# Attention's loop over groups written out, and unread products on TensorE at four places of the two FFN passes

## The chip, the cores and the metric

The kernel runs on one core of one Trainium2 chip. The metric is the device time of one execution in microseconds (us); lower is better. The core's engines work side by side and meet at semaphores: TensorE (PE, with its weight loads as PEld), VectorE (DVE), ScalarE (ACT), GpSimd (POOL) and SyncE (SP), which issues most of the DMAs.

## The reference, cut to what matters

One input of 1024 tokens by 256 features goes through three residual steps.

```python
x = x + 0.5 * ffn(layernorm(x))      # first FFN pass
x = x + attention(layernorm(x))
x = x + 0.5 * ffn(layernorm(x))      # second FFN pass, same weights
```

The attention has 16 heads. The scores of a head are the sum of a 64-wide product and of a 128-wide product with rotary positions, each times a gate of its head; the mask is causal, and the heads' outputs go through `wo`.

The FFN has 16 routed experts of width 128, of which each token takes the two with the highest `logits + router_bias`, and one shared expert of width 256. An expert is `(silu(x @ Wu) * (x @ Wg)) @ Wd`.

## The kernel before, in words

The kernel is written engine by engine, with every semaphore by hand, as three blocks: `ffn_phase` (named f1 in this text), `attention_phase`, and `ffn_phase` again (f2). Tokens lie in eight tiles of 128 rows. At the end of each block the engines meet.

**One FFN pass.** DVE normalises the eight tiles (L162). PE turns each tile with two transposes against the identity (`Norm.turn`, L169). ACT copies the turned halves (L176), and DVE takes what the rounding left (L181). PE then makes the router's logits: 32 products with 32 or 16 columns each (L719, L724). The shared expert's first products follow: `up_gate(0)`, twelve products of 512 columns (L738 to L740). DVE picks each token's two experts meanwhile. `rank_tokens` (L759, L761) counts on PE, `up_gate(1)` follows, and DVE works out where each token goes. It ends in two one-hot matrices (L580), from which `invert_slots` on PE (L769, 16 products of 32 columns) makes the list of tokens for each block; DVE copies that list to `sources` (L630). GpSimd then gathers the tokens, block by block (L447). PE runs `project_down(0)` and `project_down(1)` (L750 to L752), loads 31 registers with the blocks' weight offsets, waits for the list, for DVE's adding of the shared expert (L566) and for `prod_done`, and enters the loop over the 31 blocks: `tokens_in` (two transposes, L793), `up_gate_block` (L803), `hidden_back` (L811), `down_block` (L817). After the blocks come the second half of the shared expert and, in DVE, the gathering of the blocks' results into `x`.

In f1 alone, the end of the pass also prepares the attention: DVE normalises each tile as soon as it is summed, PE turns it (`start.norm.turn`, L845), ACT and DVE copy it (L176, L181). Before the turn of tile 4 PE waits for the fourth `prod_done`, since that turn writes a bank of PSUM that `up_gate(2)` used.

**Attention.** The sixteen heads run in eight groups of two. `group(g, par, ...)` is a Python function that emits one group's work on each engine; work for the next group (its projections, rotary positions, splits of its weights) is threaded between that of the current one by a table that all engines follow. On each of the five engines group 0 is emitted once, then a loop that runs three times over a pair of groups (groups 1 to 6), then group 7. Inside the loop the group's number is a register: waits go against computed register values, and on ACT and DVE some waits (`wait_apart`) are instructions of their own followed by an increment.

```python
            group(0, 0, True, False)
            with pe.Fori(0, (GROUPS - 2) // 2) as j:
                group(2 * j + 1, 1, False, False)
                group(2 * j + 2, 0, False, False)
            group(GROUPS - 1, 1, False, True)
```

In a group PE runs scores (L1467 to L1469 into `at_S`), transposes of the probabilities (L1500), products with the values and the output projection. ACT's exponentials are L1227, and ACT copies the next weights of the projections once per group (L1292, 1024 columns).

Of the kernel before, what the change touches and what calls it, by code (L numbers as in the profile page):

```python
# [16 lines left out]
P = 128  # L17
N, D = 1024, 256
NT, KD = N // P, D // P
HALF = N // 2  # L20
# [5 lines left out]
NEXP = NSH + NE  # L26
WCOLS = 2 * KD * F + D
NB = 2 * N // P + NE - 1
W_GROUP, EARLY_GROUPS = 2, 3
HOT = NB + 1  # L30
SLOTS = 8
# [5 lines left out]
GROUPS = H // 2  # L37
# [224 lines left out]
def ffn_phase(nc, name, kept, x, xh, xl, consts, w_ffn, w_router, bias, xn_dram, y_dram, x_in, x_out, consts_in=None, start=None):  # L262
# [4 lines left out]
    with ExitStack() as ctx:  # L267
        a = Names(nc, ctx, name, kept)
        own = Names(nc, ctx, name)
        bank = a.ps("bank", [P, 8, HALF])  # L270
# [32 lines left out]
        ones = a.sb("ones", [P, P], BF16)  # L303
# [33 lines left out]
        tri_ones = a.sem("tri_ones")  # L337
# [17 lines left out]
        prod_done = a.sem("prod_done")  # L355
# [351 lines left out]

        @block.tensor
        def _(pe):
            if consts_in is not None:  # L710
                pe.wait_ge(consts_in[1], 16)
            norm.tensor(pe)
# [60 lines left out]
            up_gate(0)  # L773
            rank_tokens()
            up_gate(1)
            invert_slots()
            project_down(0)
            project_down(1)
# [5 lines left out]
            pe.wait_ge(sources_ready, 1)  # L784
            pe.wait_ge(shared_added, 2)
            pe.wait_ge(prod_done, 2)

            def tokens_in(j):
                pe.wait_ge(rows_loaded[j % SLOTS], 16 * (j // SLOTS + 1))
# [49 lines left out]
            project_down(3)  # L839
            if start is not None:  # L840
                pe.wait_ge(ht_ready, NB)
                for t in range(NT):
                    if t == 4:
                        pe.wait_ge(prod_done, 4)
                    start.norm.turn(pe, t)  # L845


DIAG = 3 * P
# [130 lines left out]
def attention_phase(nc, name, ffn_sems, start, x, consts, w_qk, w_v, w_o):  # L979

    with ExitStack() as ctx:
# [142 lines left out]
        @block.sync  # L1124
        def _(sp):
            def load_qk(g):
                sp.dma_start(raw_qk[:], w_qk[bass.ds(g, 1)].rearrange("g p n -> p (g n)")).then_inc(qk_loaded, 16)

            def load_v(g):
                sp.dma_start(raw_vo[:], w_v[bass.ds(g, 1)].rearrange("g p n -> p (g n)")).then_inc(v_loaded, 16)  # L1130

            def load_o(g):
                sp.dma_start(raw_vo[:], w_o[bass.ds(g, 1)].rearrange("g p n -> p (g n)")).then_inc(o_loaded, 16)

            def move_geo(g, par, half):

                cols = slice(half * HALF, (half + 1) * HALF)
                turned, _, _ = rope_buffers(2 * g + half)
                for which in range(2):
                    if isinstance(g, int) and g == 0 and half == 0:  # L1140
                        sp.wait_ge(first_geo_lo, which + 1)
                    else:
                        sp.wait_ge(geo_lo, 2 * (2 * g + half - 1) + which + 1)
                    for block_ in range(4):
                        is_k, hh = divmod(block_, 2)
                        to = HALF_G * which + (DS if hh == 0 else 0)
                        sp.dma_start(qk[to:to + HALF_G, par, is_k, hh, :, cols].bitcast(F32),
                                     turned[HALF_G * block_:HALF_G * (block_ + 1), 2 * which:2 * which + 2, :])\
                          .then_inc(geo_moved[half], 16)

            sp.wait_ge(wqk_lo, 1)
            load_qk(1)
            sp.wait_ge(wv_lo, 1)
            load_o(0)
            for half in range(2):
                move_geo(0, 0, half)

            def group(g, par, last):
                if not last:
                    sp.wait_ge(wqk_lo, g + 2)  # L1160
                    load_qk(g + 2)
                    move_geo(g + 1, 1 - par, 0)
                    sp.wait_ge(wo_lo, g + 1)
                    load_v(g + 1)
                    move_geo(g + 1, 1 - par, 1)
                    sp.wait_ge(wv_lo, g + 2)
                    load_o(g + 1)

            group(0, 0, False)
            with sp.Fori(0, (GROUPS - 2) // 2) as i:  # L1170
                group(2 * i + 1, 1, False)
                group(2 * i + 2, 0, False)
            group(GROUPS - 1, 1, True)

        @block.gpsimd
        def _(pool):
            def split(sem, done, n, lo, raw, hi):
                pool.wait_ge(sem, n)
                pool.tensor_tensor(lo, raw, hi.bitcast(F32), ALU.subtract).then_inc(done, 1)

            def rope_lows(r):
                turned, _, _ = rope_buffers(r)
                for which in range(2):
                    pool.wait_ge(geo_hi, 2 * r + which + 1)
                    pool.tensor_tensor(turned[:, 2 * which, :], turned[:, 2 * which, :], turned[:, 2 * which + 1, :],  # L1185
                                       ALU.subtract).then_inc(geo_lo, 1)

            pool.sem_clear(ffn_sems)
            for part in (LO, HI):
                for G in range(2):  # L1190
                    at = pt_col(G, QT * G + 3, 2)
                    pool.memset(pt[:, part, at:at + P].bitcast(F32), 0.0).then_inc(pt_zero, 1)
            rope_ops(pool, 1, 1, 0, 6)
            rope_lows(1)
            split(wqk_hi, wqk_lo, 2, wqk[:, LO, :], raw_qk[:], wqk[:, HI, :])

            def group(g, par, first, last):
                if not last:
                    rope_ops(pool, 2 * g + 2, 0, 0, 6)
                split(wo_hi, wo_lo, g + 1, wo[:, LO, :], raw_vo[:], wo[:, HI, :])  # L1200
                if not last:
                    rope_lows(2 * g + 2)
                    rope_ops(pool, 2 * g + 3, 1, 0, 6)
                    rope_lows(2 * g + 3)
                    split(wqk_hi, wqk_lo, g + 3, wqk[:, LO, :], raw_qk[:], wqk[:, HI, :])
                    split(wv_hi, wv_lo, g + 2, wv[:, LO, :], raw_vo[:], wv[:, HI, :])

            group(0, 0, True, False)
            with pool.Fori(0, (GROUPS - 2) // 2) as j:
                group(2 * j + 1, 1, False, False)  # L1210
                group(2 * j + 2, 0, False, False)
            group(GROUPS - 1, 1, False, True)

        @block.scalar
        def _(act):
# [120 lines left out]
                            split(v_loaded, g + 2, wv_hi, wv[:, HI, :], raw_vo[:])  # L1336

            group(0, 0, True, False)
            with act.Fori(0, (GROUPS - 2) // 2) as j:
                group(2 * j + 1, 1, False, False)  # L1340
                group(2 * j + 2, 0, False, False)
            group(GROUPS - 1, 1, False, True)

            m_end = chunk_index(GROUPS - 1, ("W", 2, 1), False, True) + 1
# [5 lines left out]
        def _(dve):  # L1350
# [98 lines left out]
                                beside(BESIDE[hh, i][part // 2])  # L1449

            group(0, 0, True, False)
            with dve.Fori(0, (GROUPS - 2) // 2) as j:
                group(2 * j + 1, 1, False, False)
                group(2 * j + 2, 0, False, False)
            group(GROUPS - 1, 1, False, True)
            m_end = chunk_index(GROUPS - 1, ("W", 2, 1), False, True) + 1
            dve.wait_ge(ot_hi, 4 * GROUPS)
# [6 lines left out]
        def _(pe):  # L1464
# [139 lines left out]
                                beside(BESIDE[hh, i][part // 2])  # L1604

            group(0, 0, True, False)
            with pe.Fori(0, (GROUPS - 2) // 2) as j:
                group(2 * j + 1, 1, False, False)
                group(2 * j + 2, 0, False, False)
            group(GROUPS - 1, 1, False, True)  # L1610

            n = read_index(GROUPS - 1, ("W", 2, 1), False, True)
# [84 lines left out]
```

## Time and profile before

| | us |
|---|---|
| median of 3 runs | 761.42 |
| range of the 3 runs | 760.64 to 763.65 |
| the profiled execution, its own time | 762.47 |
| span from its first to its last instruction | 760.7 |
| PE busy | 658.0 (86% of the span) |
| DVE busy | 486.1 (64%) |
| ACT busy | 395.0 (52%) |
| GpSimd busy | 289.8 (38%) |

Times below count from the start of the span. f1 takes the span up to 122 us, attention from there to 641 us, f2 the rest. A line of the timeline has the start, the time it took, engine, line of the kernel, operation, written and read tiles, shapes, how many are merged in it, and in square brackets the idle time of the engine before it and what ended that. "issue" means that the engine waited for nothing that the profile shows. PE's instructions overlap their neighbours, so the step from one start to the next is the price of one, not its duration. A line of the windows has the stretch, its length, the busy time of each engine with the count of its instructions, PE's granted clock (1.00 is 2.4 GHz, 0.50 is 1.2 GHz), and the DMA's share and rate.

### The profile page before, as it was taken

How to read it: one execution, taken by the hardware profiler on the slowest of the kernel's cores; microseconds unless marked ns; L12 is line 12 of the kernel's file. 1: busy time of each engine (PE TensorE's matmuls, PEld its weight loads, DVE VectorE, ACT ScalarE, POOL GpSimd, SP SyncE). 2: the span in 40 equal slices, each digit the busy share in tenths (PEclk: the TensorE clock that was granted, in tenths of full speed). 3: DMA queues.
4: the chain of work that ended last, by engine and by line, in shares of the span. 5: the costliest groups of instructions: out<-in, count | busy, mean ns of one | idle time of the engine just before them, and what ended most of it. 6: DMA issues, size and time to landing. Idle time of an engine off the chain costs nothing. (4 is left out here: it accounts for less than half of the span.)

```text
span 760.7 us, 12911 instructions
## 1 busy us (share of the span) xinstructions
PE 658.0 (86%) x3792; PEld 570.4 (75%) x3792; DVE 486.1 (64%) x1285; ACT 395.0 (52%) x880; POOL 289.8 (38%) x257
## 2 busy tenths in 40 slices
PE   4799936599899899979989988998998995979990
PEld 4688824498798798869879867887987984868870
DVE  6744385667857857737686782776768776664434
ACT  4354422575756746736575672665656652334530
POOL 1277171654363344306436431433643000057325
PEclk9799966699999999999999998999999999579995
DMA  8856331510302303122030230203202001926724
GB/s 299 311 149 165 97 105 49 138 45 26 98 11 60 97 2 71 43 58 51 20 97 19 52 99 3 70 1 97 58 13 70 1 1 45 374 69 172 139 89 141
DMA packets 37270, 66.64 MB, mean 88 GB/s; under 512 B 5904, under 2 KB 18064, under 8 KB 37072
## 3 DMA queue, kind: packets, MB, share of 16 engines
q1 hardware_dynamic: 32688, 53.42, 23.5%
q0 software_dynamic: 4512, 12.33, 7.2%
q8 instruction: 39, 0.64, 0.4%
q14 instruction: 31, 0.25, 0.1%
HBM read 37.68 MB, written 11.27 MB: 64 GB/s over the span
## 5 line engine op out<-in xcount | busy, mean ns | idle before, releaser
L1227 ACT ACTIVATE at_probs<-at_S,at_low 128x128 f32<-128x128 f32 (+7 forms) x128 | 95.4, 745 | 40.2 <-DVE at_low L1355 39.9
L1366 DVE TENSOR_TENSOR at_pt<-at_TR,at_pt 128x512 fp32r<-128x512 f32 (+1 forms) x192 | 100.6, 552 | 20.5 <-ACT at_pt L1236 18.7
L1355 DVE CUSTOM_DVE_ANT_0 at_S<-at_S,st_mask 128x128 f32<-128x128 f32 (+7 forms) x128 | 97.0, 758 | 16.1 <-PE at_S L1469 13.8
L1236 ACT ACTIVATE at_pt<-at_TR 128x512 fp32r<-128x512 f32 (+1 forms) x192 | 87.1, 490 | 31.9 <-PE at_TR L1500 31.2
L1500 PE MATMUL at_TR<-all_consts,at_probs 128*128 128x128 f32 x576 | 86.3, 277 | 15.2 <-DVE at_pt L1366 11.9
L447 POOL DMA_INDIRECT f_rows<-xn_dram,f_sources x62 | 59.5, 960 | 81.2 <-DVE f_sources L630 56.6
L1500 PEld LDWEIGHTS at_TR<-all_consts,at_probs 128*128 128x128 f32 x576 | 66.6, 141 | 26.1 <-DVE at_pt L1366 14.8
L1096 POOL TENSOR_TENSOR at_rot<-at_rot,st_cs 128x512 f32<-128x512 f32 x14 | 18.0, 1287 | 169.2 <-ACT at_x L1251 169.2
L1467 PE MATMUL at_S<-at_qk 128*128 128x512 f32 (+1 forms) x192 | 73.3, 382 | 9.1 <-issue 8.9
L1467 PE MATMUL at_M<-at_pt,at_v 128*128 128x512 f32 x192 | 67.8, 353 | 0.9 <-DVE at_pt L1366 0.9
L1469 PE MATMUL at_S<-at_qk 128*128 128x512 f32 (+1 forms) x192 | 67.4, 351 | 0.0
L1468 PE MATMUL at_S<-at_qk 128*128 128x512 f32 (+1 forms) x192 | 67.3, 351 | 0.0
L1185 POOL TENSOR_TENSOR at_rot<-at_rot 128x512 f32<-128x512 f32 x28 | 35.5, 1292 | 81.8 <-ACT at_rot L1272 81.8
L1469 PE MATMUL at_M<-at_pt,at_v 128*128 128x512 f32 x192 | 66.5, 347 | 0.0
L1468 PE MATMUL at_M<-at_pt,at_v 128*128 128x512 f32 x192 | 66.4, 346 | 0.0
L803 PE MATMUL f_bank<-f_w_routed,f_xt 128*128 x248 | 65.4, 387 | 0.9 <-ACT f_xt L502 0.9
L1467 PE MATMUL at_M<-all_xh,st_wqk 128*128 128x512 f32 x128 | 56.2, 439 | 10.4 <-DVE at_qk L1392 7.0
L1376 DVE SCALAR_TENSOR_TENSOR all_x<-at_M,at_inv,all_x 128x256 f32<-128x256 f32 x128 | 55.4, 475 | 2.9 <-PE at_M L1469 2.9
L657 DVE TENSOR_TENSOR f_b_hid<-f_bank,f_b_silu 128x128 f32<-128x128 f32 x62 | 18.1, 292 | 60.7 <-ACT f_b_silu L508 60.7
L1468 PE MATMUL at_M<-all_xl,st_wqk 128*128 128x512 f32 x128 | 53.5, 418 | 0.0
L1469 PE MATMUL at_M<-all_xh,st_wqk 128*128 128x512 f32 x128 | 53.2, 415 | 0.0
L1409 DVE TENSOR_TENSOR at_ot<-at_M,at_ot 128x512 fp32r<-128x512 f32 x31 | 21.3, 688 | 45.8 <-ACT at_ot L1286 45.8
(190 smaller groups left out, 1686.9 us busy)
## 6 DMA issues: line engine op xcount, KB each, us to landing
at_qk<-at_rot SPq DMA_DIRECT2D x120, 128.0 KB, 2.4
f_w_routed<-in_w_ffn SPq DMA_DIRECT2D x16, 768.0 KB, 11.0
y_dram<-f_rows SPq DMA_DIRECT2D x30, 256.0 KB, 2.9
st_raw_qk<-in_w_qk SPq DMA_DIRECT2D x9, 512.0 KB, 3.4
xn_dram<-f_rows SPq DMA_DIRECT2D x4, 512.0 KB, 8.8
st_raw_vo<-in_w_v SPq DMA_DIRECT2D x8, 256.0 KB, 2.7
st_raw_vo<-in_w_o SPq DMA_DIRECT2D x8, 256.0 KB, 2.8
f_w_raw<-in_w_ffn SPq DMA_DIRECT2D x4, 384.0 KB, 4.8
```

The lines of the kernel that those rows point to most:

```text
L447: pool.indirect_dma_start(out=rows[:, j % SLOTS, :], out_offset=None, in_=xn_dram[:], in_offset=bass.IndirectOffsetOnAxis(ap=sources[:, j: ...
L803: last = pe.matmul(bank[:, 2 + j % 2, 0:2 * F], xt[:, j % 2, k * P:(k + 1) * P], w_routed[:, bass.ds(w_of[j] + 2 * k * F, 2 * F)], start=( ...
L1185: pool.tensor_tensor(turned[:, 2 * which, :], turned[:, 2 * which, :], turned[:, 2 * which + 1, :], ALU.subtract).then_inc(geo_lo, 1)
L1227: act.activation(probs_of(i, n), scores_of(i, n), ACT.Exp, bias=low[:, i % 4:i % 4 + 1], scale=-1.0, accum_out=total[:, i % 4:i % 4 + 1]). ...
L1236: act.activation(pt_cells(HI, i // QT, kt0, n, i % QT), TR[:, (BATCH[i] + c) % 2, 0:n, :], ACT.Copy)\
L1355: dve.tensor_tensor_reduce(scores_of(i, n), scores_of(i, n), mask[:, N - n:N], 1.0, 3.0e38, ALU.add, ALU.min, low[:, i % 4:i % 4 + 1]).the ...
L1366: dve.tensor_tensor(pt_cells(LO, i // QT, kt0, n, i % QT), TR[:, (BATCH[i] + c) % 2, 0:n, :], pt_cells(HI, i // QT, kt0, n, i % QT).bitcas ...
L1376: op = dve.scalar_tensor_tensor(at, M[:, bank, j * D:(j + 1) * D], inv_of(par, hh, i + j, 1), at, ALU.mult, ALU.add)
L1467: pe.matmul(out, left[0], right[0], start=start, stop=False)
L1468: pe.matmul(out, left[0], right[1], start=False, stop=False)
L1469: return pe.matmul(out, left[1], right[0], start=False, stop=stop)
L1500: last = pe.transpose(TR[:, (BATCH[i] + c) % 2, k, :], row[:, (kt0 + k) * P:(kt0 + k + 1) * P], ident[:])
```

## The change

The loop over pairs of groups goes away on all five engines: groups 1 to 6 are emitted one after the other, with the group's number as a constant, so that register arithmetic, the branch back and the separate waits of the loop go too. Nothing else of the attention's order changes.

In `ffn_phase`, a helper `keep_busy(b, times)` emits products on PE of a 128x128 tile of ones (bf16) with itself, repeated to 512 columns, into PSUM bank b. Nobody reads them and they wait for nobody. They stand at four places: 24 ahead of the first transposes (after a new wait for GpSimd's two memsets at the start of the pass), 10 between `up_gate(1)` and `invert_slots`, 8 between PE's last waits and the loop over blocks, and, in f1 alone, 5 after each of the first seven turns for the attention. For these last the wait for the fourth `prod_done` moves ahead of all turns.

```diff
+BUSY_HEAD, BUSY_ROUTE, BUSY_GATHER, BUSY_TAIL = 24, 10, 8, 5
...
         def _(pe):
+            def keep_busy(b, times):
+                for _ in range(times):
+                    pe.matmul(bank[:, b, :], ones[:], ones[:].unsqueeze(1).broadcast_to([P, HALF // P, P]),
+                              start=True, stop=True)
+
+            pe.wait_ge(tri_ones, 2)
+            keep_busy(7, BUSY_HEAD)
             if consts_in is not None:
                 pe.wait_ge(consts_in[1], 16)
             norm.tensor(pe)
...
             up_gate(1)
+            keep_busy(4, BUSY_ROUTE)
             invert_slots()
...
             pe.wait_ge(prod_done, 2)
+            keep_busy(3, BUSY_GATHER)
...
                 pe.wait_ge(ht_ready, NB)
+                pe.wait_ge(prod_done, 4)
                 for t in range(NT):
-                    if t == 4:
-                        pe.wait_ge(prod_done, 4)
                     start.norm.turn(pe, t)
+                    if t < NT - 1:
+                        keep_busy(3, BUSY_TAIL)
...
             group(0, 0, True, False)
-            with pe.Fori(0, (GROUPS - 2) // 2) as j:
-                group(2 * j + 1, 1, False, False)
-                group(2 * j + 2, 0, False, False)
+            for g in range(1, GROUPS - 1):
+                group(g, g % 2, False, False)
             group(GROUPS - 1, 1, False, True)
```

The last hunk stands likewise for SP, GpSimd, ACT and DVE.

## Rows read from the trace of the kernel before

**Rows 1.** The page's second part: PE's granted clock in 40 equal slices of the span.

```profile
PEclk9799966699999999999999998999999999579995
```

**Rows 2.** Timeline of ACT: the copy of the projections' weights, once per group.

```profile
318.00 1.07 ACT L1292 ACTIVATE st_wqk<-st_raw_qk 128x1024 fp32r<-128x1024 f32 x1
385.37 1.07 ACT L1292 ACTIVATE st_wqk<-st_raw_qk 128x1024 fp32r<-128x1024 f32 x1
446.40 1.07 ACT L1292 ACTIVATE st_wqk<-st_raw_qk 128x1024 fp32r<-128x1024 f32 x1
514.60 1.06 ACT L1292 ACTIVATE st_wqk<-st_raw_qk 128x1024 fp32r<-128x1024 f32 x1
575.67 1.06 ACT L1292 ACTIVATE st_wqk<-st_raw_qk 128x1024 fp32r<-128x1024 f32 x1
```

**Rows 3.** Timeline of PE: the first product after each branch back.

```profile
330.67 0.44 PE L1467 MATMUL at_S<-at_qk 128*128 128x384 f32 x1 [4.08 <-issue]
459.83 0.68 PE L1467 MATMUL at_S<-at_qk 128*128 128x384 f32 x1 [4.85 <-issue]
```

**Rows 4.** Timeline of PE: neighbouring products of 512 columns, two pairs.

```profile
332.76 0.63 PE L1467 MATMUL at_M<-all_xh,st_wqk 128*128 128x512 f32 x1
333.18 0.63 PE L1468 MATMUL at_M<-all_xl,st_wqk 128*128 128x512 f32 x1
...
336.44 0.39 PE L1467 MATMUL at_M<-at_pt,at_v 128*128 128x512 f32 x1
336.67 0.40 PE L1468 MATMUL at_M<-at_pt,at_v 128*128 128x512 f32 x1
```

**Rows 5.** Timeline of f1's start: transposes, first logits, first product of the shared expert.

```profile
10.22 3.65 PE L169 MATMUL f_bank<-all_consts,f_rows 128*128 128x128 f32 x16 [10.22 <-DVE f_rows L162]
...
13.52 1.21 PE L719 MATMUL f_bank<-f_rw_parts,all_xh 128*128 128x32 f32 x8
...
17.26 0.77 PE L738 MATMUL f_bank<-all_xh,f_w_hi 128*128 128x512 f32 x1
```

**Rows 6.** Timeline of f2's start: the memset, normalising, transposes, logits, the shared expert.

```profile
641.98 0.20 POOL L436 MEMSET f_before<- 128x128 bf16 x1
...
645.91 2.68 DVE L162 TENSOR_SCALAR f_rows<-all_x,f_mv,f_rstd 128x256 f32<-128x256 f32 x8
646.37 3.68 PE L169 MATMUL f_bank<-all_consts,f_rows 128*128 128x128 f32 x16 [5.87 <-DVE f_rows L162]
...
649.70 1.87 PE L719 MATMUL f_bank<-f_rw_parts,all_xh 128*128 128x32 f32 x8
...
656.53 0.77 PE L738 MATMUL f_bank<-all_xh,f_w_hi 128*128 128x512 f32 x1
```

**Rows 7.** Timeline: the inversion in f1, and DVE's copy of its result in f1 and f2.

```profile
28.16 3.59 PE L769 MATMUL f_bank<-f_block_token,f_row_hot 128*128 128x32 f32 x16 [3.09 <-DVE f_row_hot L580]
...
31.80 0.19 DVE L630 CAST f_sources<-f_bank 128x31 uint32<-128x31 f32 x1 [0.70 <-PE f_bank L769]
...
671.36 0.19 DVE L630 CAST f_sources<-f_bank 128x31 uint32<-128x31 f32 x1
```

**Rows 8.** Timeline of PE: the first transposes of the loop over blocks, f1 and f2.

```profile
38.14 0.63 PE L793 MATMUL f_bank<-all_consts,f_rows 128*128 128x128 f32 x4 [2.23 <-DVE all_x L566]
...
677.85 0.63 PE L793 MATMUL f_bank<-all_consts,f_rows 128*128 128x128 f32 x4 [1.43 <-DVE all_x L566]
```

**Rows 9.** Windows of PE: after the loop's start in f2, inside it in f1.

```profile
679.46:682.88 3.42, 3.42 (x11) 0.50 0.47 109
50.00:60.00 10.00, 10.00 (x57) 1.00 0.65 185
```

**Rows 10.** Timeline: f1's last two turns, ACT's next copy, the attention's first product.

```profile
118.77 1.22 PE L169 MATMUL f_bank<-all_consts,f_rows 128*128 128x128 f32 x4 [1.61 <-DVE f_rows L162]
...
120.02 1.08 ACT L176 ACTIVATE all_xh<-f_bank 128x512 fp32r<-128x512 f32 x2 [1.59 <-PE f_bank L169]
...
123.35 0.79 PE L1467 MATMUL at_M<-all_xh,st_wqk 128*128 128x512 f32 x1 [3.37 <-POOL at_pt L1192]
```

More of the change, by code:

```diff
@@ L1169, in _ @@
             group(0, 0, False)
-            with sp.Fori(0, (GROUPS - 2) // 2) as i:
-                group(2 * i + 1, 1, False)
-                group(2 * i + 2, 0, False)
+            for g in range(1, GROUPS - 1):
+                group(g, g % 2, False)
             group(GROUPS - 1, 1, True)
@@ L1208, in _ @@
             group(0, 0, True, False)
-            with pool.Fori(0, (GROUPS - 2) // 2) as j:
-                group(2 * j + 1, 1, False, False)
-                group(2 * j + 2, 0, False, False)
+            for g in range(1, GROUPS - 1):
+                group(g, g % 2, False, False)
             group(GROUPS - 1, 1, False, True)
@@ L1338, in _ @@
             group(0, 0, True, False)
-            with act.Fori(0, (GROUPS - 2) // 2) as j:
-                group(2 * j + 1, 1, False, False)
-                group(2 * j + 2, 0, False, False)
+            for g in range(1, GROUPS - 1):
+                group(g, g % 2, False, False)
             group(GROUPS - 1, 1, False, True)
@@ L1451, in _ @@
             group(0, 0, True, False)
-            with dve.Fori(0, (GROUPS - 2) // 2) as j:
-                group(2 * j + 1, 1, False, False)
-                group(2 * j + 2, 0, False, False)
+            for g in range(1, GROUPS - 1):
+                group(g, g % 2, False, False)
             group(GROUPS - 1, 1, False, True)
@@ L1606, in _ @@
             group(0, 0, True, False)
-            with pe.Fori(0, (GROUPS - 2) // 2) as j:
-                group(2 * j + 1, 1, False, False)
-                group(2 * j + 2, 0, False, False)
+            for g in range(1, GROUPS - 1):
+                group(g, g % 2, False, False)
             group(GROUPS - 1, 1, False, True)
```

## The prediction

> **What bounds the kernel now.** I read the page first. PE is busy for 86% of the span, and its granted clock is full nearly everywhere; the low slices lie in the two FFN passes and in two spots of the attention [rows 1]. So there are two kinds of loss to look for: time in which PE stands still, and time in which it works at 1.2 GHz instead of 2.4.
>
> In the attention I used one instruction that ACT runs once per group as a clock for the groups. Its steps are 67.37, 61.03, 68.20 and 61.07 us [rows 2]. The 61 us steps are pairs of groups that follow each other inside one pass of the loop; the two long steps hold the two branches back. The excess is 67.37 - 61.03 = 6.34 and 68.20 - 61.07 = 7.13, together 13.5 us. PE's timeline shows what it is made of: at each branch PE stands still for 4.08 and 4.85 us, and the wait is put down to "issue", that is to nothing that another engine owed it [rows 3]. What is left of the excess (about 2.3 us each) follows from the stall: products of 512 columns come every 0.42 us right after it, and every 0.23 us a little later [rows 4], so the clock had fallen while PE had nothing to do.
>
> In the FFN passes I read the timelines of the four places. At f1's start 16 transposes take 3.65 us [rows 5], in f2 3.68 us [rows 6]. The first logits then take 1.21 us in f1 and 1.87 us in f2 for the same 8 products [rows 5, 6]: f1 got its full clock by then, f2 did not. The whole stretch of the logits is 17.26 - 13.52 = 3.74 us in f1 and 656.53 - 649.70 = 6.83 us in f2.
>
> **The loop written out.** Its branches go on all engines, so PE's stall and its cold restart go with them: 13.5 us. What hides nothing here is the rest of a group, which runs 61.03 us either way. The code that replaces the branch is straight-line, as are the step from group 1 to 2 and those inside each pass, and they show no stall. The register arithmetic and separate waits go as well. PE in these groups waits for others only a little, so this is worth between 0 and a few tenths of a us for each of six groups; no row shows it alone. I take 0.5 in all and keep 0 to 2.
>
> Here a rule of the Trainium skill stands against the row. The page "Advanced Engine Details and Errata", under Control Flow Timing, gives about 108 ns for a compare-and-branch; by it the two branches would return some 0.2 us in place of 13.5. The trace differs: the measured standstill is 4.08 and 4.85 us [rows 3]. The last rival below holds the case in which that standstill belongs to something other than the branch.
>
> **The price of an unread product.** No row shows the bf16 product of ones. The nearest are the attention's products with 512 columns: 0.23 us at full clock, 0.42 us at half [rows 4]. I use both as bounds.
>
> **The 24 at the head.** In f1 they can start about 1.2 us into the span, when GpSimd has made the same tiles, and end by 11.5 us even if all run at 0.42; most likely by 9, before the first transposes at 10.22 [rows 5]. Cover is DVE's normalising; without it, or all at half clock, the cost is 1.3 us. In f2 PE can start after the memset at 642.18, with the full clock still on from the attention: 24 x 0.23 = 5.5 us, so to 647.7, which delays the first transposes (646.37) by 1.3 us. That is recovered: DVE needs 2.68 us for the eight tiles anyway, and 16 transposes at full clock take half of 3.68 us, so they end near 649.5 instead of 650.05 [rows 6]. ACT's copies pace the next step, and the logits start at about 649.7 as before. What can be won in f2 is the logits, 6.83 - 3.74 = 3.1 us, and 12 products of `up_gate(0)` at 12 x 0.2 = 2.4 us, together 5.5 us if the clock holds through the logits; 0 if it falls at once. In f1 the clock did fall by 17.3 us, after nothing but logits (the product at 17.26 lasts 0.77 us), so it will not hold all the way: I take half, 2.7 us. In f1 the gain is at most 1.0 us from the transposes (3.65 against 2.68) and some 0.9 us from `up_gate(0)`, and the loss is up to 3.1 us if the clock now falls ahead of the logits, where before it had just risen [rows 5]. I take 0.
>
> **The 10 ahead of the inversion.** 10 x 0.23 = 2.3 us fit into the 3.09 us that PE idles there; at 0.42 they would overrun by 1.1 us. The inversion takes 3.59 us at a low clock and could take some 2. But DVE waited only 0.70 us for it in f1 and not at all in f2 [rows 7]; its own routing work is late next. So the gain is 0 to 0.7 us; I take 0.5 for both passes.
>
> **The 8 ahead of the blocks.** These stand behind PE's last wait and ahead of `tokens_in`. PE started on the blocks as soon as DVE had added the shared expert, in f1 and f2 alike [rows 8]; the tokens were there. Inside the loop PE is busy without a gap (10.00 of 10.00 us) [rows 9], so a late start is a late end. Nothing covers these products: 8 x 0.23 = 1.84 us in each pass, 3.4 us at half clock. In return f2 may keep its clock at the start of the loop, where it ran 3.42 us at half [rows 9]; at full clock that work takes 1.7 us less. I take half of that. Sum: 1.84 + 1.84 - 0.85 = 2.8 us lost.
>
> **The 5 after each turn.** Turns come at least 2 us apart, paced by DVE, and 5 x 0.23 = 1.15 us fit between; at 0.42 they take 2.1 us and just fit. Only the last turn has no room: it follows turn 6 at once [rows 10], and now waits for 5 products. ACT's copy at 120.02 moves by 0.5 to 1.9 us, and with it the whole attention. In return the attention's first products may run at full clock; about 7 x 0.2 = 1.4 us at most. The moved wait for `prod_done` costs nothing, since `project_down(3)` needs what comes after it; were that not so, the first turn and all engines behind it would wait. I take a loss of 0.5 us.
>
> **The sum.** 13.5 + 0.5 + 0 + 2.7 + 0.5 - 2.8 - 0.5 = 13.9 us less. The profiled execution took 762.47 us itself and lies 1.05 us above the median of 761.42; its span leaves 1.8 us around it, which the change doesn't touch. I take the sum off the median: 747.5 us.
>
> **The rivals.** (a) *The products keep the clock through the FFN passes.* For it: a clock once up holds through the loop over blocks and the attention. Against: it fell in f1 after logits alone. Each term at its good end: f1's head 1.9, f2's 5.5, inversion 0.7, blocks -3.7 + 1.7, turns -0.5 + 1.4, together 7.0 instead of -0.1: about 740.5 us. (b) *The clock falls between the places anyway*, so only the products' own time shows: blocks -3.7, turns -1.9, the rest 0, together -5.6: 753.0 us. For it: PE still idles while DVE routes. (c) *Slower than before: the products themselves run at 1.2 GHz.* At 0.43 each the head ends at 11.5 in f1 (1.3 late) and at 652.5 in f2 (6.1 late), the inversion is 1.2 late twice, the blocks 3.4 twice, the last turn 2.1: 18.7 us against 14.0 gained, 766.1 us. It decides once more than 14 us of products stand on the path. Against it: f2 enters with the full clock on. (d) *The standstill was not the branch's* and returns somewhere in the longer code: nothing gained there, 761.5 us. Against it: no standstill within a pass.
>
> **How the numbers follow.** Forecast 0.64, (a) 0.12, (b) 0.18, (c) 0.02, (d) 0.04. The range has to reach (b), and covers the two loss bounds of the head and of the blocks: 753.5 at the top; at the bottom 741.5, which leaves out the far half of (a). Left out are about 0.1 of (a), and (c) and (d). A measurement of this kernel tells 0.5%, or 3.8 us, from no change. Forecast, (a) and (b) are all faster by more: 0.94; same is (d), 0.04; slower is (c), 0.02.
>
> **What would show it.** ACT's weight copy should step by about 61 us through all groups, with no "issue" wait over 1 us on PE and full clock throughout the attention. f2's 8 first logits should take nearer to 1.2 than 1.87 us. The blocks' first transposes should come 8 products after DVE's adding, some 1.8 us late in each pass. ACT's copy at the end of f1 should start 0.5 to 1.9 us later after DVE's last normalised tile. The prediction is wrong if steps of over 63 us stay in the attention, or if the FFN passes together move by more than 6 us.

## The result, and the profile after

The changed kernel takes 740.33 us (median of 4 runs, 738.12 to 741.17) where the kernel before takes 762.53 us beside it (4 runs, 760.64 to 767.52): a ratio of 0.968, 95% interval 0.965 to 0.972. In a second set of runs it took 743.59 us beside 765.07, a ratio of 0.973 [0.968, 0.977]. The prediction of 747.5 us was too high, and its range ended at 741.5, just above the result. The sign was right; the size was not.

The profiled execution of after took 740.38 us, with a span of 738.7 against 760.7. This is where the 22.0 us lie. The passes are cut at GpSimd's memset of the attention's `at_pt` and at its first memset of f2; f2 ends with DVE's last adding, 2.1 us ahead of the span's end in both kernels. The start of the attention ends, and its six steps from group to group begin, at ACT's third weight copy.

| us | f1 | attention's start | six group steps | rest of the attention | f2 |
|---|---|---|---|---|---|
| before | 122.7 | 73.4 | 379.6 | 66.2 | 116.7 |
| after | 125.5 | 71.0 | 363.0 | 66.1 | 111.1 |
| difference | +2.8 | -2.4 | -16.6 | -0.1 | -5.6 |

The page's granted clock of after, in 40 slices, answers [rows 1]:

```profile
PEclk9899987899999999999999999999999999999995
```

The dip in the middle of the attention (the 8 of before) is gone, and so is the deep one at f2's start (its 5 and 7). Where f1 ends and the attention begins the clock still falls (6, 6, 6 became 8, 7, 8), so the full clock throughout the attention that the prediction asked for is there only from 146 us on. ACT's weight copy, in the timeline of after, answers [rows 2]:

```profile
317.43 1.06 ACT L1301 ACTIVATE st_wqk<-st_raw_qk 128x1024 fp32r<-128x1024 f32 x1
377.93 1.06 ACT L1301 ACTIVATE st_wqk<-st_raw_qk 128x1024 fp32r<-128x1024 f32 x1
438.43 1.06 ACT L1301 ACTIVATE st_wqk<-st_raw_qk 128x1024 fp32r<-128x1024 f32 x1
498.91 1.06 ACT L1301 ACTIVATE st_wqk<-st_raw_qk 128x1024 fp32r<-128x1024 f32 x1
559.41 1.07 ACT L1301 ACTIVATE st_wqk<-st_raw_qk 128x1024 fp32r<-128x1024 f32 x1
```

All steps are 60.5 us, and in them no wait of PE over 1 us is put down to "issue". Two things are to be seen in that. The long steps are gone, as forecast (6.34 + 7.13 = 13.5 us). But the short ones have changed too: 61.03 became 60.50, and 0.53 us in each of six groups is 3.2 us, where the prediction allowed 0.5.

PE's timeline at f2's start, which answers [rows 6], with the products of ones as L713:

```profile
625.85 5.35 PE L713 MATMUL f_bank<-f_ones 128*128 128x512 bf16 x24 [1.74 <-POOL f_before L437]
631.04 1.91 PE L170 MATMUL f_bank<-all_consts,f_rows 128*128 128x128 f32 x16
633.35 1.03 PE L727 MATMUL f_bank<-f_rw_parts,all_xh 128*128 128x32 f32 x8 [0.39 <-ACT all_xh L177]
...
644.54 2.33 PE L713 MATMUL f_bank<-f_ones 128*128 128x512 bf16 x10
647.79 2.20 PE L777 MATMUL f_bank<-f_block_token,f_row_hot 128*128 128x32 f32 x16 [0.92 <-DVE f_row_hot L581]
...
656.66 1.89 PE L713 MATMUL f_bank<-f_ones 128*128 128x512 bf16 x8 [1.82 <-DVE all_x L567]
658.39 0.60 PE L803 MATMUL f_bank<-all_consts,f_rows 128*128 128x128 f32 x4
```

A product of ones steps by 5.35/24 = 0.22 us. The logits took 1.03 us where f2 of before had 1.87, the transposes 1.91 where it had 3.68, the inversion 2.20, as in f1 of after, where [rows 7] has 3.59 in f1 and f2 of before had 3.02. The eight products ahead of the blocks stand on the path as forecast: the first block's transposes come 1.73 us after them.

### The profile page after: what moved, and what is told of

It reads as the page before. It is cut to its first block and busy times, and to the rows that moved or that the text cites. A ratio compares the mean times of both kernels' runs of the same rounds, so it can differ in the third digit from the quotient of the medians.

```text
span 738.7 us, 11831 instructions
## 1 busy us (share of the span) xinstructions
PE 670.1 (91%) x3911; PEld 566.7 (77%) x3911; DVE 483.2 (65%) x1285; ACT 394.2 (53%) x880; POOL 289.5 (39%) x257
## 5 line engine op out<-in xcount | busy, mean ns | idle before, releaser
L1507 PE MATMUL at_TR<-all_consts,at_probs 128*128 128x128 f32 x576 | 84.2, 274 | 16.1 <-ACT at_probs L1236 8.3
L1245 ACT ACTIVATE at_pt<-at_TR 128x512 fp32r<-128x512 f32 (+1 forms) x192 | 87.0, 490 | 22.0 <-PE at_TR L1507 21.5
L1474 PE MATMUL at_S<-at_qk 128*128 128x512 f32 (+1 forms) x192 | 72.0, 375 | 0.2 <-ACT at_probs L1236 0.2
L1476 PE MATMUL at_S<-at_qk 128*128 128x512 f32 (+1 forms) x192 | 66.6, 347 | 0.0
L1475 PE MATMUL at_S<-at_qk 128*128 128x512 f32 (+1 forms) x192 | 66.5, 346 | 0.0
L1474 PE MATMUL at_M<-all_xh,st_wqk 128*128 128x512 f32 x128 | 54.6, 427 | 8.4 <-DVE at_qk L1400 4.7
L1476 PE MATMUL at_M<-all_xh,st_wqk 128*128 128x512 f32 x128 | 52.1, 407 | 0.0
```

Of the source, the lines that this page charges most:

```text
L1245: act.activation(pt_cells(HI, i // QT, kt0, n, i % QT), TR[:, (BATCH[i] + c) % 2, 0:n, :], ACT.Copy)\
L1474: pe.matmul(out, left[0], right[0], start=start, stop=False)
L1475: pe.matmul(out, left[0], right[1], start=False, stop=False)
L1476: return pe.matmul(out, left[1], right[0], start=False, stop=stop)
L1507: last = pe.transpose(TR[:, (BATCH[i] + c) % 2, k, :], row[:, (kt0 + k) * P:(kt0 + k + 1) * P], ident[:])
```

## The experiments

**The two parts apart.** `loop_only` is the kernel before with the loop written out on all five engines and no products: the last hunk of the change alone. `busy_only` is the changed kernel with that hunk taken back: the loop is there again on all engines, and the products stay.

> The kernel before with the loop over groups written out on all five engines; no unread products. Theory: the written-out loop carries 13.5 us of branches and about 3.1 us of lighter waits (six groups at 0.53), so 762.5 - 16.6 = 745.9 us, ACT's weight copy steps by 60.5 us in every group, and the FFN passes look as before. Rival: part of the attention's gain came from the products at the end of the first pass; then this run stays above 748, or its steps stay at 61.0 us.

> The changed kernel with the loop over groups put back on all five engines; the products stay at their four places. Theory: the products win about 5.5 us, nearly all in the second pass, so 757 us, with the attention's steps at 61.0 and about 67 to 68 us again. Rival: the products win no more than they cost, and the 5.5 us of the two traces were the luck of where the clock rose; then 761 to 763 us.

Measured: `loop_only` 742.98 us, ratio 0.970 [0.965, 0.975]; `busy_only` 748.18 us, ratio 0.978 [0.974, 0.982]. The first has the steps of 60.5 us that were expected, and lies 2.9 us under the expected time. The second lies 9 us under its own: with the loop back, its six steps are 60.95 to 61.08 us, and none is long. Its weight copy on both sides of the first branch back, at 325 us, stands here with a step of 61.08 us, where before has 67.37 [rows 2]:

```profile
317.67 1.06 ACT L1303 ACTIVATE st_wqk<-st_raw_qk 128x1024 fp32r<-128x1024 f32 x1
...
378.75 1.06 ACT L1303 ACTIVATE st_wqk<-st_raw_qk 128x1024 fp32r<-128x1024 f32 x1
```

Products that nobody reads, all of them in the FFN passes, had removed the standstill of a loop in the attention. The branch as such was not the cause.

What the branch itself takes is in the view of one line of the kernel, with the shortest, the middle and the longest of its three records (the third one leaves the loop). First before, then `busy_only`:

```profile
L1607 PEldq COMPARE_BRANCH  x3: 76/5062/5828, 325.4 to 583.0; - x3
```

```profile
L1618 PEldq COMPARE_BRANCH  x3: 76/220/233, 325.1 to 569.2; - x3
```

The same branch took 5.06 and 5.83 us in one kernel, 0.22 and 0.23 us in the other. The DMA view tells what it was waiting for. Packets, megabytes and share of the queue that brings PE its instructions (q8; its packets in the whole span are 33 in after and 22 in `pe_loop` below, which differs from after in PE's code alone), from 316 to 575 us, in before:

```profile
q8 instruction: 18, 0.29, 0.5%
```

In `busy_only` the same stretch has no line for q8; the only instruction queue in it is this one, for the other engines:

```profile
q14 instruction: 11, 0.09, 0.1%
```

So in before PE's instructions were fetched anew in every pass through the loop, in pieces of 0.29 MB / 18 = 16 KB, and four of the pieces began within some 10 us after each branch. In `busy_only` 260 us of attention, from 316 to 576 us, ran without one fetch: the loop's code stayed where it was.

**Moving the code.** The products of `busy_only` put 154 more instructions (77 products with their weight loads) ahead of the loop. If that is what counts, products that do next to nothing must do the same. `shift_154` is the kernel before with 77 products of 16 columns at f1's head. `busy_256` is `busy_only` with 51 such products more, which makes 256 in all; a piece of 16 KB holds some 256 instructions by the count of PE's records between two fetches.

```diff
 shift_154, against the kernel before (shift_256: range(128))
+            pe.wait_ge(tri_ones, 2)
+            if start is not None:
+                for _ in range(77):
+                    pe.matmul(bank[:, 7, 0:16], ones[:], ones[:, 0:16], start=True, stop=True)
 busy_256, against busy_only, behind the turns at f1's end
+                    for _ in range(51):
+                        pe.matmul(bank[:, 3, 0:16], ones[:], ones[:, 0:16], start=True, stop=True)
```

> The kernel before, loop kept, with 77 products of ones of only 16 columns (154 instructions with their weight loads) where PE idles at the head of the first pass. They are too short to hold a clock and end before the first transposes. Theory of placement: the loop's branch stalls only where the first instructions of the loop have been dropped by the time it is taken, and 154 instructions more ahead of it move that as the unread products do in the run with the loop put back, whose trace shows no stall: both long steps of the attention become 61 us, about 13.5 us less than the kernel before. Rival, the prediction's reading: a branch back stalls wherever it lies; then steps of 67 to 68 us stay, and the time is that of the kernel before.

> The changed kernel with the loop over groups put back, as before in busy_only, and 51 further products of 16 columns (102 instructions) after the last turn of the first pass, where PE idles for 3 us: 256 instructions more than the kernel before ahead of the loop. Theory of placement: the instruction queue brings PE's code in packets of 16384 bytes, one per some 256 recorded instructions, so the loop lies as in the kernel before and the two stalls come back: steps of 67 to 68 us, and some 13 us more than busy_only. Rival: the products cured the stall in another way, through the clock or the queue; then the steps stay at 61 us.

Measured: `shift_154` 748.12 us, ratio 0.978 [0.971, 0.986], with six steps of 61.00 to 61.07 us. Useless work on PE made the kernel 16 us faster, 13.5 of it in the two steps. `busy_256` took 752.29 us, ratio 0.984 [0.978, 0.990], and had one long step, 68.73 us, at the second branch, where two were expected; the first cost nothing. The next three tell place from chance.

> The kernel before once more. If the fetch at the branch is a property of where the code lies, both long steps (67 to 68 us) are there again at the same two branches, and PE's branch record is 5 to 6 us twice. If it is chance, one of them or neither is. The second pass's low clock at its start: 17 us again if it goes with the loop kept and no products, shorter if it is chance.

> The kernel before, with 128 products of 16 columns (256 instructions, the number that one fetch brings) at the head of the first pass; the loop stays. If what counts is where the code lies within a fetch of 256 instructions, this is the kernel before again: both steps 67 to 68 us. If it is how much code stands ahead of the loop, or chance, one long step or none; with none the time is 13 us under the kernel before, less 2 to 4 us for the products.

> The kernel with the loop put back, the products and 51 small ones more, once more. If its one long step (the second branch, 68.7 us) belongs to the code, it is the second branch again, and the first costs nothing; if it is chance, another count of long steps.

Measured: `before_again` 760.43 us, long steps of 66.97 and 68.26 us at the same branches as before. `shift_256`, 765.03 us, both long again at 68.48 us, although its loop lies 256 instructions further on. `busy_256_again` 745.10 us, no long step at all. The branch records, in the order `before_again`, `shift_154`, `shift_256`, `busy_256`, `busy_256_again`:

```profile
L1607 PEldq COMPARE_BRANCH  x3: 76/5197/5686, 326.2 to 583.6; - x3
```

```profile
L1611 PEldq COMPARE_BRANCH  x3: 76/220/229, 329.8 to 574.0; - x3
```

```profile
L1611 PEldq COMPARE_BRANCH  x3: 76/5953/5982, 329.4 to 588.4; - x3
```

```profile
L1620 PEldq COMPARE_BRANCH  x3: 84/229/5620, 326.4 to 578.5; - x3
```

```profile
L1620 PEldq COMPARE_BRANCH  x3: 76/220/229, 326.3 to 570.4; - x3
```

What follows: the wait is for the fetch of the loop's first instructions. It is there at all four branches back of the two executions of before. It is at none where the code has moved by 154 instructions (`busy_only`, `shift_154`), and it is back at both of `shift_256`, where the code has moved by 256, one piece. So where the loop begins within a piece counts. It is not all that counts: the loop of `busy_256` lies 256 instructions further on too, and of the four branches back of its two executions, which ran the same code, one waited. Nor is anything seen to have pushed its code out: between the first branch of `busy_256`, which found its target, and the second, which fetched it, q8 has no packet. By what rule a branch waits there was not settled.

The Trainium skill, on the page "Runtime: NRT & Kernel Launch", section "Instruction fetch mechanics", says that instructions are fetched in order in blocks of 16 KiB, that a taken branch whose target is outside the current window of two pages forces a fetch before the engine can go on, and gives PE's store as 128 KiB. The fetches at the branches of before agree, with 5 to 6 us as the price. The two pages don't: one pass of the loop has some 1,590 records on PE, 6.2 pieces, and `busy_only` branched back over it twice without a fetch. As an estimate from the 128 KiB: the loop touches 7 or 8 of the 8 pieces that the store would hold, and with pieces fetched ahead it would fit or not by where it begins. No run here shows the store's size, and the estimate leaves the one fetch of `busy_256` unexplained.

**The half microsecond in each step.** The loop is kept on one engine alone and written out on the others.

> The changed kernel with the loop kept on ACT alone. Theory: what makes a group 60.5 instead of 61.0 us is ACT's register arithmetic and separate waits, 381 register instructions in the trace of before, the most of any engine beside PE: the group's step goes back to 61.0 us. Rival: DVE's; then it stays at 60.5 us here.

> The changed kernel with the loop kept on DVE alone. Theory, that ACT's register instructions cost the 0.5 us per group: the step stays at 60.5 us here. Rival, that DVE's 339 register instructions cost it: 61.0 us.

> The changed kernel with the loop kept on PE alone. The loop on ACT alone made the steps 60.84 to 60.93 and on DVE alone 60.62 to 60.67, against 60.50 with none and 61.0 with all; if the two are all of the half microsecond, the steps are 60.5 here with PE's branch resident. A branch that fetches makes one or two of them 66 to 68. If PE's own waits on registers cost as ACT's do, the steps are 60.7 to 60.9.

The weight copy at the same two groups, in the timelines of `act_loop`, `dve_loop` and `pe_loop`:

```profile
259.92 1.06 ACT L1301 ACTIVATE st_wqk<-st_raw_qk 128x1024 fp32r<-128x1024 f32 x1
...
320.85 1.06 ACT L1301 ACTIVATE st_wqk<-st_raw_qk 128x1024 fp32r<-128x1024 f32 x1
```

```profile
259.80 1.06 ACT L1301 ACTIVATE st_wqk<-st_raw_qk 128x1024 fp32r<-128x1024 f32 x1
...
320.44 1.06 ACT L1301 ACTIVATE st_wqk<-st_raw_qk 128x1024 fp32r<-128x1024 f32 x1
```

```profile
257.55 1.06 ACT L1301 ACTIVATE st_wqk<-st_raw_qk 128x1024 fp32r<-128x1024 f32 x1
...
318.04 1.06 ACT L1301 ACTIVATE st_wqk<-st_raw_qk 128x1024 fp32r<-128x1024 f32 x1
```

Steps of 60.93, 60.64 and 60.49 us, against 60.50 with no loop. Over all six steps ACT's loop costs 0.40 us a group and DVE's 0.15; PE's own, whose branch found its target, costs 0.02. Together that is 0.57 us, near the 0.53. What held PE up is what ACT and DVE do more in a loop, not what PE does. Neither of the two theories, ACT's or DVE's alone, is the whole of it; most is ACT's. ACT's two steps with its branch back in them are no longer than the others (60.91 and 60.92 us, against 60.84 to 60.93), so the cost lies in the groups' bodies, in register arithmetic or separate waits; these two were not told apart. The times were 746.05, 746.83 and 741.11 us, one run each, too few to show half a microsecond a group.

**The products, one place at a time.** The changed kernel with one of the four counts at zero, or with two.

```diff
-BUSY_HEAD, BUSY_ROUTE, BUSY_GATHER, BUSY_TAIL = 24, 10, 8, 5
+BUSY_HEAD, BUSY_ROUTE, BUSY_GATHER, BUSY_TAIL = 0, 10, 8, 5    # no_head
+BUSY_HEAD, BUSY_ROUTE, BUSY_GATHER, BUSY_TAIL = 24, 10, 0, 5   # no_gather
+BUSY_HEAD, BUSY_ROUTE, BUSY_GATHER, BUSY_TAIL = 24, 10, 8, 0   # no_tail
+BUSY_HEAD, BUSY_ROUTE, BUSY_GATHER, BUSY_TAIL = 24, 10, 0, 0   # head_route
```

> The changed kernel without the 24 products at the head of the two passes (the wait for the memsets stays). Theory: they hold the clock through the second pass's logits, worth about 4 us there, and about 1 us in the first pass: without them 745 us, and the second pass's logits take 6.8 us again where the changed kernel took 3.6. Rival: the second pass of the kernel before was only unlucky; then 741 to 742 us and logits of 4 to 5 us.

> The changed kernel without the 8 products ahead of the loop over blocks. Theory as predicted: they stand on the path in both passes, 1.84 us each, and give back at most 1.7 us of clock in the second: without them 738 us, and the first transposes of the blocks start about 1.8 us earlier in both passes. Rival: without them the clock falls at the start of both loops over blocks and costs as much as it saves: 740 to 742 us.

> The changed kernel without the five products between the turns at the end of the first pass. The prediction put these at +0.5 us. If they only stand in PE's way there (35 products of 0.22 us, in waits), the first pass is 0 to 2 us shorter, 123.5 to 125.5, and the time 738.5 to 740.5. If they keep the clock up for attention's first steps, the prologue of attention lengthens from 71.0 towards 73.4 and the time is 740.5 to 743.

> The changed kernel with the products of the head and of the inversion alone, without those ahead of the blocks and between the turns. If those two only delay PE (prediction: +2.8 and +0.5 us), the time is 737 to 738; if they carry the clock (rows of the run without the blocks' products: first pass 1.0 shorter, attention 1.1 and second pass 1.4 longer), it is 741 to 742.5.

> The changed kernel as it is, beside the same kernel without its products on the same chip, to size the products by themselves. Theory A (the products keep the clock up, and that is worth a few us in the FFN passes): 740, 2 to 4 us under the kernel without products. Theory B (the products pay back in PE time what they give in clock): within 1 us of it. In the profile: steps of 60.5 us, first pass 125.5, second pass 111.1, at most 7 us of low clock in the second pass.

> The kernel before with the loop over groups written out and no products. Theory A: 743. Theory B: 740 to 741. In the profile: steps of 60.5 us; the low clock at the start of the second pass is either 10 us of it in short pieces, as in the first run of this kernel (pass 112.0), or one piece of 17 us, as in the kernel before (pass 116.7). The second would say that the two are chance and that the kernel before's second pass was a slow sample; the first, that the loop's shape goes with it.

Beside the first two splits: `no_head` 745.58 us, ratio 0.975 [0.971, 0.979]; `no_gather` 742.09, 0.968 [0.963, 0.973]. Beside each other: `after_again` 743.59, 0.973 [0.968, 0.977]; `loop_again` 749.56, 0.978 [0.973, 0.983]; `no_tail` 742.49, 0.971 [0.967, 0.974]; `head_route` 741.29, 0.971 [0.967, 0.975]. These intervals overlap, and single runs of one kernel differ by 3 to 12 us. Side by side, all products together are worth 6.0 us in `after_again` against `loop_again`, more than either theory said. But `busy_only` lies 5.2 us above `loop_only` beside it, and the loop takes only 3.2 of that, so there the products seem to cost 2.0; one of its six runs was profiled, and whether a branch fetched in the others is not known. No single place can be told from zero by the times, and no version beats the changed kernel by more than the measurement can tell.

So the expectations came out only in part. `no_head` has the 745 us of its theory, but its profiled run, one of its two fastest, has f2's logits in 3.78 us, not in 6.8. `no_gather`, `no_tail` and `head_route` came out at or inside the times given for products that carry the clock; these ranges are narrower than what single runs differ by. `loop_again` has one cold piece of 17 us at f2's start, like before and unlike `loop_only`: that is chance, and does not go with the loop's shape. The profiles tell more:

| us | f1 | attention's start | f2 |
|---|---|---|---|
| no products: before, before_again | 122.7, 124.5 | 73.4, 72.4 | 116.7, 114.1 |
| no products: loop_only, loop_again | 127.4, 127.2 | 71.1, 73.5 | 112.0, 115.6 |
| all products: after, after_again | 125.5, 127.5 | 71.0, 71.0 | 111.1, 111.3 |
| all products: busy_only, act_loop | 124.7, 128.1 | 71.0, 71.0 | 112.2, 111.6 |
| all products: dve_loop, pe_loop | 128.2, 126.0 | 71.0, 71.0 | 113.9, 111.1 |
| no_head, no_gather | 125.4, 124.5 | 71.0, 72.1 | 112.9, 112.5 |
| no_tail, head_route | 126.6, 123.7 | 73.2, 72.4 | 114.0, 112.8 |

The mean of the four profiles without products against that of the six with all of them: f1 125.5 and 126.7, the attention's start 72.6 and 71.0, f2 114.6 and 111.9. By these means the products cost 1.2 us in f1, bring 1.6 at the attention's start and 2.7 in f2, 3.1 us together. The four profiles differ among themselves by 4.7 us in f1 and in f2, the six by 3.5 and 2.8, so these two differences are not firm. The attention's start is firmer. The products at the turns seem to hold it at 71.0: every kernel that has them and the eight ahead of the blocks shows it; without them it is 72.4 to 73.6, but for `loop_only` with 71.1 and `shift_256` with 71.0, so it can be had by chance as well.

How much of one pass is chance is seen at f2's logits without any products, in `loop_only` and in `loop_again`, which are the same code:

```profile
635.45 1.33 PE L719 MATMUL f_bank<-f_rw_parts,all_xh 128*128 128x32 f32 x8
```

```profile
637.87 1.87 PE L719 MATMUL f_bank<-f_rw_parts,all_xh 128*128 128x32 f32 x8
```

And at f1's logits with all products, in `after` and in `after_again`:

```profile
9.82 2.60 PE L170 MATMUL f_bank<-all_consts,f_rows 128*128 128x128 f32 x16 [1.02 <-DVE f_rows L163]
12.40 1.04 PE L727 MATMUL f_bank<-f_rw_parts,all_xh 128*128 128x32 f32 x8
```

```profile
9.70 3.01 PE L170 MATMUL f_bank<-all_consts,f_rows 128*128 128x128 f32 x16 [1.53 <-DVE f_rows L163]
12.36 1.87 PE L727 MATMUL f_bank<-f_rw_parts,all_xh 128*128 128x32 f32 x8
```

The 24 products at f1's head ran in both, and in the second the clock stood at 1.2 GHz through the logits all the same. Of the eleven profiles with these 24 products four have that slow head, of the five with no product there two. It moves `rank_tokens` from 20 to 22 us into the span to 24 to 26, some 4 us. Of the six kernels with all products the three with the slow head have f1 2.5 us longer on the mean, the largest part of what their profiles differ by. Without products f2's start differs as much: 20.0 us up to `rank_tokens` in before and `loop_again`, 16.2 in `loop_only`.

## Why the prediction was wrong, step by step

The path was right and two terms had the wrong size. The register arithmetic and separate waits of the loop were put at 0.5 us, 2 at most, and measured 3.2. The products at their four places were put at a loss of 0.1 us, and by the means of the profiles they are a gain of about 3.1, which is less firm.

**The two long steps, 13.5 us: right in size, wrong in cause.** The excess of [rows 2] and the standstill of [rows 3] went in full, and nothing came back in their place. But the prediction read "issue" at a branch as the branch's price. It is the price of a fetch that the branch forces in this layout; without the fetch the branch takes 0.22 us. The rival "the standstill was not the branch's" was weighed as a standstill that would return in longer code; it did not see that the branch may also be free. Had the products come alone, the prediction would have left the 13.5 us where they were, and `busy_only` shows them gone. That the size came out right is in this part luck: written-out code takes the branch away whatever made it wait. PE's instruction packets around the branch, which the trace of before held, would have shown the fetch.

**Register arithmetic and separate waits: the term that failed.** The prediction took 0.5 us in all and bounded it by 2, because PE "waits for others only a little". Measured: 0.53 us in each of six groups, 3.2 us, 0.40 of it from ACT and 0.15 from DVE. The bound was wrong because it looked at PE's waits alone. The idle time of PE in one group went down by only 0.17 us (2.39 to 2.22); the rest shows as instructions that follow each other more closely. Summed from start to start, the transposes of one group take 7.13 us in before and 6.87 in after, the score products 15.18 and 14.70, the output projection 8.05 and 8.22.

**The four places of products: +0.1 us predicted, about -3.1 by the means.**

- *Head.* f1: 0 predicted; up to `rank_tokens` the means are 0.6 us apart, where single profiles differ by 5. f2: 2.7 us predicted, half of what the logits and `up_gate(0)` could give. From the first memset to `rank_tokens` it takes 15.6 to 17.2 us in the six profiles with all products, and 16.2, 17.2, 20.0 and 20.0 in the four without: 2.3 us on the mean, near the value taken. But the 24 alone don't make it: it is 16.1 in `no_head`, which lacks them, and 17.5 in `no_gather`, `no_tail` and `head_route`, which have them. So the value was right by luck as much as by its reason. The first logits came at 1.03 us, as the prediction asked.
- *Inversion.* 0.5 us for both passes predicted. From DVE's overflow step to its copy of the list it is 7.87 to 7.89 us in both passes of every kernel with these products, and 8.1 to 8.7 in before, `before_again`, `loop_only` and `loop_again`: 0.2 to 0.8 us in each pass, 1.0 for both on the mean. The term had half the size.
- *Blocks.* 2.8 us lost predicted, 1.84 in each pass less a return of 0.85 in f2. The first transposes were late as forecast (1.73 us in f2 of after). From the list to the last block's transposes it takes 56.1 us in f1 and 55.7 in f2, the means of the ten profiles with these products, and 54.9 and 55.1 in the six without (before, `before_again`, `loop_only`, `loop_again`, `no_gather`, `head_route`). So some 1.8 us are lost in the two passes together, not 2.8: there is a return in f1 as well, which the prediction left out. The prediction took the eight at full clock, with 3.4 us at half clock as its bound; in f1 of after they took 3.12 us, against 1.89 in f2.
- *Turns.* 0.5 us lost predicted. Both halves were seen and their sum had the wrong sign. In after, ACT's copy starts 2.42 us after DVE's last normalised tile began, in before 1.20: 1.2 us late, within the 0.5 to 1.9 named. From the last block's transposes to the end of f1 it takes 38.5 us with all products and 37.2 without, on the mean. The attention's start then gives back 1.6 us on the mean, 2.2 in `after_again` against `no_tail`, where at most 1.4 was allowed. The two together are some 0.3 us gained.

DVE's last normalised tile in before, from which its copy at 120.02 [rows 10] is counted, and then the timeline of after at the last turn:

```profile
118.82 0.42 DVE L162 TENSOR_SCALAR f_rows<-all_x,st_mv,st_rstd 128x256 f32<-128x256 f32 x1
```

```profile
120.42 0.41 DVE L163 TENSOR_SCALAR f_rows<-all_x,st_mv,st_rstd 128x256 f32<-128x256 f32 x1
...
120.84 1.74 PE L713 MATMUL f_bank<-f_ones 128*128 128x512 bf16 x5
122.42 0.38 PE L170 MATMUL f_bank<-all_consts,f_rows 128*128 128x128 f32 x2
122.84 1.08 ACT L177 ACTIVATE all_xh<-f_bank 128x512 fp32r<-128x512 f32 x2 [2.81 <-PE f_bank L170]
```

**The new sum.** 13.5 + 3.2 + 3.1 = 19.8 us, against 13.9 predicted and 21.5 to 22.2 measured between medians. Of the 8 us that the prediction lacked against the result, 2.7 are the waits, 3.2 the products, and some 2 are not told apart from chance and stay open. The rival that gave 740.5 us is near the result but not what happened: it put 7.0 us into the FFN passes and 14.0 into the loop, where the means give 3.1 and 16.7.

**Chance in the profile of before.** One profile carried the prediction, and of all profiles here its f2 was the slowest (116.7; 114.1 in `before_again`), its f1 the fastest. The prediction took each as what the kernel does.

## What to carry to other kernels

A long wait of an engine for nothing at a loop's branch is to be read with the packets of that engine's instruction queue: where they come right at the branch, what costs is the fetch, and moving the code, by work of no use even, can remove it or bring it in; so a change that adds instructions ahead of a loop may gain or lose through the loop. A loop on engines that are far from busy (ACT 52%, DVE 64%), with its register arithmetic and separate waits, can cost the busiest engine time even where that engine's own wait list hardly shows it. Where the clock's course differs from run to run, one profile's cold stretch is no term of a sum; it takes several profiles of the same kernel.

## What the runs showed of the hardware

- The same branch on PE takes 0.22 us with its target at hand and 5.1 to 6.0 us where the target has to be fetched, and behind it the engine runs at 1.2 GHz (products of 512 columns every 0.42 us for 0.23 [rows 4]); one code did either in two executions.
- A loop of 6.2 pieces of 16 KB on PE ran two passes, 260 us, without a fetch of PE's code.
- 154 instructions of next to no work on PE made the kernel 16 us faster; 256 did not.
- A loop kept on ACT, which is busy half of the time, costs PE 0.40 us in a group of 61 us; PE's own loop, with its target at hand, costs 0.02.
- After the same 24 products at f1's head the clock was at 2.4 GHz through the logits in some executions and at 1.2 GHz in others, 4 us apart at `rank_tokens`.
